# An S4 + mixture-of-experts layer on eight cores: 12 instead of 8 expert chunks ahead of the loop that builds the convolution kernel, 20 instead of 24 inside it

## The chip, the cores and the metric

One Trainium2 chip, 8 cores. Each core takes one batch element (4096 tokens of 1024 channels) and works alone; nothing passes between cores. The metric is the device time of the slowest core in microseconds (us), lower is better.

## The reference, cut to what matters

```python
xn = layernorm(x)                                   # x: 8 x 4096 x 1024
# S4 branch: a long convolution, with a kernel built from 64 complex modes per channel
dtA  = dt[:, None] * A
coef = C * (exp(dtA) - 1.0) / A
kern = 2.0 * einsum('hn,hnl->hl', coef, exp(dtA[:, :, None] * arange(4096))).real
y = irfft(rfft(xn, 8192) * rfft(kern, 8192))[:, :4096]
y = gelu(y + xn * D);  a, g = split(y @ W_out + b_out);  attn = a * sigmoid(g)
# feed-forward branch: 16 experts, each dense over all tokens, two of them weighted in, and a shared one
h  = silu(xn @ We1[e] + be1[e]) * (xn @ We3[e] + be3[e])       # e = 0..15, 1024 -> 512
z  = silu(xn @ ws1 + bs1) * (xn @ ws3 + bs3) @ ws2 + bs2       # shared, 1024 -> 1024
out = x + attn + sum_e combine[e] * (h[e] @ We2[e] + be2[e]) + z
```

## The kernel before, in words

The program is written as phases (`emit_p0` to `emit_p7`); each engine has one instruction stream, in the order in which the code is emitted, and the streams meet only at semaphores. All engines take their work strictly in that order.

- p0, p0b, p1 (lines 205 to 518): layer norm, the transposed activations `xnF` (all 4096 tokens, kept in SBUF), the gate.
- p2 (`emit_p2`, line 575): builds the convolution kernel and its forward FFT. A prologue on VectorE and ScalarE makes powers of exp(dtA) and small tables, which GpSimd stores to `dF8` (lines 824, 826). Then a loop over `NKG = 32` groups of 32 channels (line 865). A group is, in order: VectorE's 18 tensor operations that expand the tables into `Ur, Ui, Vr, Vi` (lines 882 to 899, "table stage"); 64 small matmuls (lines 912, 915), which may start when line 899 is done; then four passes of a two-step FFT (lines 948 and 963 on TensorE, 977 to 987 on ScalarE, 1002 to 1007 on VectorE), whose results GpSimd stores to `dKLOC` (line 1020, 32 small transfers for a group). The single buffer `xbuf` between ScalarE and these stores makes ScalarE's line 986 wait for the stores of the pass before. VectorE's table stage of the next group comes right behind its last FFT operation of this one (line 1007).
- p5 (`p5_chunk`, line 1440), interleaved with p2: the first feed-forward layer. It has 576 units, each one tile of 128 hidden rows by 512 tokens: 8 matmuls with `w1b` (line 1464), 8 with `w3b` (line 1469), a Silu and a copy on ScalarE (lines 1488, 1492), and two 128 KB stores by GpSimd to `dS` and `dH` (lines 1503, 1506). A chunk is 18 units in a row. It uses TensorE, ScalarE and GpSimd and nothing of VectorE. 32 units share one pair of weights; behind unit 31, 63, 95 and so on up to 511 GpSimd issues the weight load for two pairs later (`wload`, line 1419: two transfers, float32 in HBM to bfloat16). ScalarE's line 1488 waits for the stores of two units before.
- Where a chunk stands in the streams is written out by hand: 8 chunks between the prologue and the loop (line 831, "the front" below), and 24 chunks behind groups of the loop (line 1022): the bounds `8 + (g_ * 24) // 32` to `8 + ((g_ + 1) * 24) // 32` give one chunk behind each group except groups 0, 4, 8, ..., 28. So 24 groups have a chunk and 8 have none.
- p3 is the FFT convolution, p4 the output projection, p6 the second feed-forward layer, p7 the final sum. They start when p2 and p5 are done.

The lines that set a group's place relative to a chunk:

```python
for c5 in range(8):                       # 831, the front
    p5_chunk(cx, st5, c5)
...
v.wait_ge(ct.h, pe0g - DPEg + 4)          # 874: VectorE's tables of group g wait for the 64 small matmuls of group g-1
...
t.wait_ge(cv.h, v0 + 18)                  # 905: TensorE's group g waits for its tables
```

Of the kernel before, what the change touches and what calls it, by code (L numbers as in the profile page):

```python
# [574 lines left out]
def emit_p2(cx):  # L575
# [7 lines left out]
    with p2:  # L583
# [244 lines left out]
                        sfb.val += 32  # L828
                    nfb += 1

        for c5 in range(8):
            p5_chunk(cx, st5, c5)

        NKG = 32
# [30 lines left out]
        for g_ in range(NKG):  # L865
# [72 lines left out]
            for it in range(5):  # L938
# [70 lines left out]
                def _(g, it=it):  # L1009
                    if it >= 1:  # L1010
                        b = it - 1
                        g.wait_ge(ca.h, xev_end[b])
                        for par in range(2):
                            for pr in range(4):
# [4 lines left out]
                                         [(256, 64), (128, 2), (1, 128)])  # L1019
                                g.dma_start(out=dst, in_=src).then_inc(sgk.h, 16)  # L1020
                                sgk.val += 16
            for c5 in range(8 + (g_ * 24) // 32, 8 + ((g_ + 1) * 24) // 32):
                p5_chunk(cx, st5, c5)
    p5_close(cx, st5)
    cx.p2_done = True
# [811 lines left out]
```

## Time and profile before

| what | us |
|---|---|
| median of 3 timed runs | 9621.97 (9592.37 to 9808.79) |
| the profiled execution | 9533.02 |
| its span (slowest core, core 2) | 9531.5 |
| spans of the 8 cores | 9454.6 to 9531.5 |
| TensorE busy, of the span | 4568.7 (48%) |
| VectorE busy | 4186.1 (44%) |
| ScalarE busy | 2325.5 (24%) |
| GpSimd busy | 1790.3 (19%) |

Of the span, the front lasts to 1801.5 us and the loop from there to about 4840 us. A busy share is an average over stages that have different limits; "idle before" is the time an engine stood still just ahead of an instruction, with what ended it. The granted clock (PEclk) is a share of 2.4 GHz, so 1.00 is 2.4 GHz and 0.50 is 1.2 GHz; a value between is a stretch that held both.

### The profile page before, as it was taken

The numbers are of one execution on the slowest core, as the hardware profiler recorded it, in microseconds if no ns is written. First come the engines' busy times: TensorE is split into PE (matmuls) and PEld (weight loads), VectorE is DVE, ScalarE is ACT, GpSimd is POOL, SyncE is SP. The second block draws the span as 40 slices with busy tenths as digits, with TensorE's granted clock in tenths as the row PEclk, the third lists the DMA queues.
The fourth block names the chain that finished last, engine by engine and source line by source line (L and its number), as shares of the span: only waits on it lengthen the run. The fifth ranks groups of instructions, "written<-read, shape, count | busy, mean of one in ns | idle before, by whom it ended". The sixth has DMA issues, their size and how long they took to land.

```text
span 9531.5 us, 88093 instructions; the slowest of 8 cores (9454.6 to 9531.5 us)
## 1 busy us (share of the span) xinstructions
PE 4568.7 (48%) x26752; PEld 2612.8 (27%) x26752; DVE 4186.1 (44%) x6602; ACT 2325.5 (24%) x3354; POOL 1790.3 (19%) x3087
## 2 busy tenths in 40 slices
PE   0100069685666755756753333333244355555552
PEld 0100024332333322323321111111111245554452
DVE  7155530244445354444435555555444234444443
ACT  1011023343343434433433333333111000000000
POOL 1000022333333333333322222222000000000000
PEclk9955589787787877878765555555577677887786
DMA  3601223222231321322111111111100655455458
GB/s 137 146 16 28 35 71 88 58 74 52 62 70 52 73 55 46 80 53 62 53 43 27 27 27 27 28 27 28 45 29 19 112 107 103 100 99 99 99 111 210
DMA packets 753014, 637.18 MB, mean 67 GB/s; under 512 B 241089, under 2 KB 653121, under 8 KB 751506
## 3 DMA queue, kind: packets, MB, share of 16 engines
q0 software_dynamic: 173088, 345.61, 14.8%
q1 hardware_dynamic: 475490, 259.72, 12.9%
q10 hardware_dynamic: 103968, 26.22, 1.6%
q8 instruction: 220, 3.60, 0.2%
q14 instruction: 248, 2.03, 0.1%
HBM read 398.38 MB, written 267.52 MB: 70 GB/s over the span
## 4 chain that ended last, share of the span: by engine, by line
PE 32%; DVE 25%; DMA 19%; ACT 9%; issue 7%; POOL 3%; SPq 1%; another core or an unknown queue 1%; DVEq 1%; ACTq 1%; POOLq 0%
PE PS L1464 9%; PE PS L1469 9%; PE PS L1654 9%; DMA p_h<-dH 7%; POOL dKLOC L1020 3%; DMA dH<-p_h 3%; DMA p_w<-we 2%; ACT L1175 2%; DMA dKLOC<-p_xbuf 2%; DMA dP<-p_at 1%; PE PS L1129 1%; DVE p_h L1672 1%; DVEq L188 1%; ACT p_gbuf L1176 1%
## 5 line engine op out<-in xcount | busy, mean ns | idle before, releaser
L1464 PE MATMUL PS<-xnF,p_w 128*128 128x512 bf16 x4608 | 1143.3, 393 | 1030.6 <-ACT p_h L1492 974.9
L1654 PE MATMUL PS<-p_h,p_w 128*128 128x256 bf16 x8192 | 955.7, 282 | 760.9 <-DVE p_h L1678 633.2
L1469 PE MATMUL PS<-xnF,p_w 128*128 128x512 bf16 x4608 | 1097.6, 381 | 0.0
L1654 PEld LDWEIGHTS PS<-p_h,p_w 128*128 128x128 bf16 x8192 | 826.7, 101 | 890.1 <-issue 769.6
L1464 PEld LDWEIGHTS PS<-xnF,p_w 128*128 128x128 bf16 x4608 | 459.3, 101 | 1617.9 <-issue 1117.0
L1002 DVE TENSOR_TENSOR p_tw<-p_gbuf,s_t1r 128x512 bf16<-128x512 bf16 x128 | 54.4, 425 | 1928.9 <-ACT p_gbuf L978 1928.9
L1672 DVE SCALAR_TENSOR_TENSOR p_h<-p_h,sb_be_t,p_s 128x256 bf16<-128x256 bf16 x1024 | 495.7, 484 | 852.1 <-DMA p_h<-dH 758.0
L1020 POOL DMA_DIRECT2D dKLOC<-p_xbuf x1024 | 599.8, 770 | 993.6 <-ACT p_xbuf L987 979.3
L1155 PE MATMUL PS<-s_i1a,p_ybuf 128*128 128x256 bf16 x512 | 208.2, 407 | 1011.8 <-DVE p_ybuf L1227 1011.8
L1488 ACT ACTIVATE p_s<-PS,sb_be_t 128x512 bf16<-128x512 f32 x512 | 351.8, 687 | 1246.3 <-DMA dH<-p_h 802.4
L1469 PEld LDWEIGHTS PS<-xnF,p_w 128*128 128x128 bf16 x4608 | 454.7, 99 | 557.5 <-issue 24.7
L1503 POOL DMA_DIRECT2D dS<-p_s x576 | 334.4, 581 | 1309.4 <-ACT p_h L1492 1285.5
L1110 POOL DMA_DIRECT2D p_k<-dKLOC x512 | 314.0, 620 | 1100.7 <-DVE p_tw L1237 1038.2
L1360 PE MATMUL PS<-p_yg,p_wo 128*128 128x512 bf16 x1024 | 246.0, 398 | 399.8 <-DVE p_yg L1332 394.1
L1492 ACT ACTIVATE p_h<-PS 128x512 bf16<-128x512 f32 x576 | 342.5, 595 | 384.5 <-PE PS L1469 384.4
L1155 PEld LDWEIGHTS PS<-s_i1a,p_ybuf 128*128 128x128 bf16 x512 | 70.2, 137 | 1089.3 <-issue 1064.4
L1208 DVE TENSOR_TENSOR p_tw<-p_gbuf,s_t1r 128x512 bf16<-128x512 bf16 x128 | 54.5, 426 | 677.6 <-ACT p_gbuf L1176 677.6
L1506 POOL DMA_DIRECT2D dH<-p_h x576 | 333.7, 579 | 30.5 <-issue 27.9
L1703 POOL DMA_DIRECT2D dM<-p_m x16 | 14.2, 887 | 1673.2 <-DVE p_m L1687 1425.1
L1189 ACT ACTIVATE p_hbuf<-PS 128x512 bf16<-128x512 f32 x128 | 76.4, 597 | 956.2 <-PE PS L1157 925.8
L963 PE MATMUL PS<-p_grb,s_s2wr 128*128 128x256 bf16 x256 | 74.0, 391 | 457.7 <-ACT p_xbuf L987 346.1
L1360 PEld LDWEIGHTS PS<-p_yg,p_wo 128*128 128x128 bf16 x1024 | 100.2, 101 | 546.0 <-issue 447.9
(255 smaller groups left out, 7805.6 us busy)
## 6 DMA issues: line engine op xcount, KB each, us to landing
dS<-p_s POOLq DMA_DIRECT2D x576, 128.0 KB, 2.4
dH<-p_h POOLq DMA_DIRECT2D x576, 128.0 KB, 2.6
p_s<-dS SPq DMA_DIRECT2D x256, 256.0 KB, 3.1
p_h<-dH SPq DMA_DIRECT2D x256, 256.0 KB, 3.9
p_w<-we POOLq DMA_DIRECT2D x48, 1024.0 KB, 11.8
p_x<-x SPq DMA_DIRECT2D x64, 512.0 KB, 5.6
dKLOC<-p_xbuf POOLq DMA_DIRECT2D x1024, 32.0 KB, 2.1
p_k<-dKLOC POOLq DMA_DIRECT2D x512, 64.0 KB, 2.2
```

The lines of the kernel that those rows point to most:

```text
L1020: g.dma_start(out=dst, in_=src).then_inc(sgk.h, 16)
L1110: g.dma_start(out=dst, in_=src).then_inc(skb[bt % 2].h, 16)
L1155: t.matmul(og, ybuf[:, pr * 128:pr * 128 + 128], cx.cst["i1a"][:], start=(pr % 2 == 0), stop=False)
L1360: ins = t.matmul(bank, wo[:, hc * 2048 + oc * 128: hc * 2048 + oc * 128 + 128], ygb[:, hc * 512:hc * 512 + 512], start=(hc == 0), stop=(hc ...
L1464: ins = t.matmul(b1, w1b[u % 2][:, dc * 512 + ic * 128: dc * 512 + ic * 128 + 128], cx.xnF[:, dc * L + ts * 512: dc * L + ts * 512 + 512], ...
L1469: ins = t.matmul(b3, w3b[u % 2][:, dc * 512 + ic * 128: dc * 512 + ic * 128 + 128], cx.xnF[:, dc * L + ts * 512: dc * L + ts * 512 + 512], ...
L1488: ins = s.activation(s1b[n % 2][:], b1, AF.Silu, bias=bcol, scale=1.0)
L1492: ins = s.activation(h3b[n % 2][:], b3, AF.Copy)
L1503: g.dma_start(out=dst, in_=s1b[n % 2][:]).then_inc(sht[n % 2].h, 16)
L1506: g.dma_start(out=dst, in_=h3b[n % 2][:]).then_inc(sht[n % 2].h, 16)
L1654: ins = t.matmul(og, wsrc[:, ic * H + dc * 128: ic * H + dc * 128 + 128], buf[:, ic * 256:ic * 256 + 256], start=False, stop=(e == 16 and ...
L1672: vw(); vo(v.scalar_tensor_tensor(hstr[e % 4][:, sl], hstr[e % 4][:, sl], bcol[:, 0:1], sstr[e % 4][:, sl], ALU.add, ALU.mult))
```

## The change

Two bounds are changed. The front gets 12 chunks instead of 8 (chunks 8 to 11 come to it), and the loop spreads 20 chunks over its 32 groups instead of 24. A group now has a chunk unless its number, divided by 8, leaves 0, 2 or 5: 20 groups with a chunk, 12 without, and never two without in a row. All arithmetic, all tiles and the order of the 576 units are the same. The weight loads behind units 159 and 191 now fall in the front.

```diff
-        for c5 in range(8):
+        for c5 in range(12):
             p5_chunk(cx, st5, c5)
...
-            for c5 in range(8 + (g_ * 24) // 32, 8 + ((g_ + 1) * 24) // 32):
+            for c5 in range(12 + (g_ * 20) // 32, 12 + ((g_ + 1) * 20) // 32):
                 p5_chunk(cx, st5, c5)
```

TensorE at the end of the eighth chunk; L900 is the jump into the loop's block, L1448 the jump into the block of a further chunk. Before:

```order
L1464 MATMUL PS<-xnF,p_w 128x512 x8
L1469 MATMUL PS<-xnF,p_w 128x512 x8
L900 UNCONDITIONAL_BRANCH
L912 MATMUL PS<-p_Ur,p_Vr 64x64
L915 MATMUL PS<-p_Ui,p_Vi 64x64
```

With the change, at the same place:

```order
L1464 MATMUL PS<-xnF,p_w 128x512 x8
L1469 MATMUL PS<-xnF,p_w 128x512 x8
L1448 UNCONDITIONAL_BRANCH
L1464 MATMUL PS<-xnF,p_w 128x512 x8
L1469 MATMUL PS<-xnF,p_w 128x512 x8
```

The first small matmul of group 0 now stands behind 72 more units of 16 matmuls (4 chunks).

ScalarE behind the last FFT pass of group 2 (`p_xbuf` is that pass's result, `p_s` and `p_h` belong to a chunk, `p_km` and `p_gbuf` to the next group). Before:

```order
L986 ACTIVATE p_xbuf<-PS 128x512
L987 ACTIVATE p_xbuf<-PS 128x512
L1474 UNCONDITIONAL_BRANCH
L1488 ACTIVATE p_s<-PS,sb_be_t 128x512
L1492 ACTIVATE p_h<-PS 128x512
```

With the change:

```order
L986 ACTIVATE p_xbuf<-PS 128x512
L987 ACTIVATE p_xbuf<-PS 128x512
L921 UNCONDITIONAL_BRANCH
L930 ACTIVATE p_km<-PS 64x512 x4
L968 UNCONDITIONAL_BRANCH
L977 ACTIVATE p_gbuf<-PS 128x512
L978 ACTIVATE p_gbuf<-PS 128x512
```

Between groups 2 and 3 there is no chunk any more; GpSimd and TensorE show the same. On VectorE and SyncE no instruction has moved.

## Rows read from the trace of the kernel before

**Rows 1.** The page's costliest groups: line engine op | busy, mean ns | idle before, releaser.
```profile
L1464 PE MATMUL PS<-xnF,p_w 128*128 128x512 bf16 x4608 | 1143.3, 393 | 1030.6 <-ACT p_h L1492 974.9
L1002 DVE TENSOR_TENSOR p_tw<-p_gbuf,s_t1r 128x512 bf16<-128x512 bf16 x128 | 54.4, 425 | 1928.9 <-ACT p_gbuf L978 1928.9
```

**Rows 2.** Timeline of TensorE: starts of groups 0, 1 and 2 of the loop.
```profile
1801.50 0.22 PE L912 MATMUL PS<-p_Ur,p_Vr 128*64 128x64 bf16 x1
...
1868.86 0.23 PE L912 MATMUL PS<-p_Ur,p_Vr 128*64 128x64 bf16 x1 [32.89 <-DVE p_Vi L899]
...
1968.48 0.22 PE L912 MATMUL PS<-p_Ur,p_Vr 128*64 128x64 bf16 x1
```

**Rows 3.** Waits in the loop, 1801.5 to 4840 us: us in total, times, longest.
```profile
PE PS L912 <- DVE p_Vi L899: 263.4, 8, 33.1
ACT p_xbuf L986 <- DMA dKLOC<-p_xbuf: 265.6, 64, 6.5
ACT L986 <- DMA dKLOC<-p_xbuf: 212.2, 32, 8.0
```

**Rows 4.** Timeline of VectorE, group 2: first and last of 18 table operations.
```profile
1998.28 2.28 DVE L882 TENSOR_TENSOR p_tA<-p2c_pr,p2c_wr 64x2048 bf16<-64x2048 bf16 x1
...
2033.54 1.22 DVE L899 TENSOR_TENSOR p_Vi<-p_tA,p_tB 64x2048 bf16<-64x2048 bf16 x1
```

**Rows 5.** Timeline of TensorE in the front: starts of two units in a row.
```profile
1585.75 1.89 PE L1464 MATMUL PS<-xnF,p_w 128*128 128x512 bf16 x8
...
1589.20 1.89 PE L1464 MATMUL PS<-xnF,p_w 128*128 128x512 bf16 x8
```

**Rows 6.** Windows, chunks 1 to 7 of the front.
```profile
1530.00:1592.70 62.70, 62.70 (x293) 28.43 (x291) 0.00 (x0) 24.29 (x37) 19.30 (x36) 1.00 0.23 78
1592.70:1664.40 71.70, 63.87 (x289) 28.44 (x288) 0.00 (x0) 24.07 (x37) 21.16 (x38) 0.95 0.40 96
1664.40:1726.60 62.20, 62.20 (x289) 28.18 (x288) 0.00 (x0) 24.30 (x37) 19.29 (x36) 1.00 0.22 76
...
sum 481.70, PE 444.09 PEld 198.76 DVE 0.00 ACT 169.28 POOL 142.55; mean PE 63.44 PEld 28.39 DVE 0.00 ACT 24.18 POOL 20.36
```

**Rows 7.** Timeline around a weight load in the front: GpSimd's issue, ScalarE's wait.
```profile
1735.97 1.82 POOL L1419 DMA_DIRECT2D p_w<-we  x2
...
1757.26 0.69 ACT L1488 ACTIVATE p_s<-PS,sb_be_t 128x512 bf16<-128x512 f32 x1 [15.97 <-DMA dH<-p_h]
```

**Rows 8.** Windows, the 8 groups without a chunk: start:end length, busy, PEclk, DMA share.
```profile
1801.50:1868.90 67.40, 13.90 (x114) 8.28 (x114) 44.90 (x42) 20.21 (x27) 19.80 (x34) 0.53 0.09 20
...
sum 533.50, PE 110.41 PEld 66.59 DVE 359.19 ACT 161.66 POOL 158.54; mean PE 13.80 PEld 8.32 DVE 44.90 ACT 20.21 POOL 19.82
```

**Rows 9.** Windows, 5 groups with a chunk that follow one without.
```profile
1868.90:1968.50 99.60, 78.14 (x401) 37.84 (x401) 44.90 (x42) 42.74 (x62) 38.87 (x68) 0.82 0.22 62
...
sum 500.10, PE 393.78 PEld 190.01 DVE 224.51 ACT 212.19 POOL 187.08; mean PE 78.76 PEld 38.00 DVE 44.90 ACT 42.44 POOL 37.42
```

**Rows 10.** Windows, 9 groups with a chunk that follow one with a chunk.
```profile
1968.50:2067.30 98.80, 77.07 (x401) 36.54 (x400) 44.90 (x42) 43.45 (x63) 38.11 (x68) 0.84 0.33 82
...
sum 891.30, PE 693.74 PEld 328.86 DVE 404.11 ACT 391.06 POOL 347.77; mean PE 77.08 PEld 36.54 DVE 44.90 ACT 43.45 POOL 38.64
```

**Rows 11.** Windows, the 9 groups in which a weight load shows.
```profile
2067.30:2178.60 111.30, 80.12 (x402) 37.23 (x402) 44.90 (x42) 43.12 (x63) 39.94 (x70) 0.82 0.33 74
...
2344.50:2460.10 115.60, 78.64 (x401) 36.91 (x400) 44.91 (x42) 43.23 (x63) 39.91 (x70) 0.81 0.31 71
...
sum 1011.30, PE 716.31 PEld 337.05 DVE 404.11 ACT 389.03 POOL 354.66; mean PE 79.59 PEld 37.45 DVE 44.90 ACT 43.23 POOL 39.41
```

**Rows 12.** Timeline where the front gets going: ScalarE, and GpSimd's last prologue store.
```profile
1268.27 0.69 ACT L1488 ACTIVATE p_s<-PS,sb_be_t 128x512 bf16<-128x512 f32 x1 [440.09 <-DMA dH<-p_h]
...
1259.85 0.54 POOL L826 DMA_DIRECT2D dF<-p_tbi  x1
1260.37 0.59 POOL L1503 DMA_DIRECT2D dS<-p_s  x1
```

## The prediction

> **What bounds the kernel now.** I read the page first. In its costliest groups the reader is to see two large idle times that belong to the same stage: TensorE stands still 974.9 us ahead of line 1464 until ScalarE's line 1492, and VectorE 1928.9 us ahead of line 1002 [rows 1]. Neither engine is full; what matters is which waits for which in each part of p2. So I went to the timeline of TensorE and took the starts of the loop's groups: 1801.50, 1868.86, 1968.48 us [rows 2]. Group 0 has no chunk and lasts 67.4 us; group 1 has one and lasts 99.6 us. The rows ahead of the starts say why. Group 1 starts after TensorE has stood still for 32.89 us, released by line 899, the last table operation. Group 2 starts with no idle time: TensorE came straight from its chunk. The waits of the whole loop agree: line 912 waited for line 899 in 8 places, 263.4 us in all, one for each group without a chunk [rows 3].
>
> So a group has two stages. First comes the FFT stage, a chain through TensorE, ScalarE, VectorE and the `dKLOC` stores. Then VectorE builds the next tables, from 1998.28 to 2033.54 + 1.22 = 2034.8 us, that is 36.5 us [rows 4], while TensorE, ScalarE and GpSimd either run a chunk or do nothing for the loop. A chunk is longer than the tables: two units in a row start 3.45 us apart [rows 5], so 18 of them take 62.1 us, and a chunk's window in the front is 62.2 us [rows 6]. With a chunk the chunk is the bound, without it VectorE is. In the loop, about half of every chunk is therefore free. In the front VectorE has nothing to do at all: busy 0.00 us over chunks 1 to 7 [rows 6]. There a chunk costs all of its time. This is the whole question of this change: it moves four chunks from where they are half hidden to where nothing hides them.
>
> **What the front gains in length.** The windows of chunks 1 to 7 sum to 481.7 us [rows 6]. Seven chunks at 62.2 us, the window of one without a load, are 435.4 us. The rest, 46.3 us, belongs to four weight loads, issued behind units 31, 63, 95 and 127: 11.6 us each. The rows around the last of them show the mechanism: the load is issued at 1735.97 us, and ScalarE's line 1488 then waits 15.97 us for the `dH` store of two units before, which shares the DMA engines with the load [rows 7]. Chunks 8 to 11 bring 4 x 62.2 = 248.8 us and two loads (behind units 159 and 191) at 11.6 us, 23.2 us. The front becomes longer by 272.0 us. All of it lies on the path, since group 0's first small matmul stands behind it on TensorE and VectorE's tables of group 1 wait for that matmul. ScalarE (24.3 us busy of 62.2) and GpSimd (19.3 us) keep up in the front as they do now, with the instructions and DMAs of the four chunks counted in these windows.
>
> **What the loop loses in length.** The 8 groups without a chunk sum to 533.5 us, 66.7 us each [rows 8]. For groups with a chunk and no visible load there are two kinds: behind a group without a chunk 500.1 / 5 = 100.0 us [rows 9], behind a group with one 891.3 / 9 = 99.0 us [rows 10]. Before, the loop has 8 of the first kind (one behind each chunkless group) and 16 of the second: 800.2 + 1584.5 = 2384.7 us. After, 12 and 8: 1200.2 + 792.3 = 1992.5 us. (One of these stands for the tail of the last group, the same in both.) That is 392.2 us less, and four more chunkless groups at 66.7 us give back 266.8 us. The saving is 125.4 us, some 31 us for a chunk.
>
> **The loads that leave the loop.** 9 groups show one: 1011.3 / 9 = 112.4 us, 13.3 us above the 99.0 us [rows 11]. The loop issues 12, so three are hidden; among them, by its place, is the load behind unit 159: it is issued two units before chunk 8 ends, and the next group lasts 98.8 us [rows 10], no longer than its kind. The load behind unit 191 is the one in group 3, 111.3 us [rows 11], 12.3 us above. So of the two loads that move to the front, one was free in the loop and one cost 12.3 us. Each costs 11.6 us in the front, as counted above. The ten left sit at the same units of the same chunks, and what they hide in (the group behind) is there in both orders.
>
> **The sum.** +272.0 - 125.4 - 12.3 = +134.3 us. On the profiled execution (9533.0 us, of which 9531.5 us is the span) that is 9667 us. The median of the timed runs stands 89 us above the profiled execution, and the change touches nothing of what may set them apart, so I add the sum to the median: 9622 + 134 = 9756 us, 1.4% slower. A measurement of this kernel can tell about 2% (192 us) from no change, so this would be within it.
>
> **The bounds.** The front's load: the nearest rows go from 71.7 - 62.2 = 9.5 us to the 16.6 us of the dearest group with a load in the loop (115.6 - 99.0) [rows 6, 11]; two of them, 19 to 33 us. What leaves the loop with two loads: from nothing (both hidden) to twice 16.6 = 33 us. Everything else has been seen in its own place. Low: 248.8 + 19 - 125.4 - 33 = +109. High: 248.8 + 33 - 125.4 - 0 = +156. I take 134, since each load is placed by its unit.
>
> **A rule that would make the front dearer.** The windows of the fifth and seventh chunk, without a load, have a granted clock of 1.00, 2.4 GHz, while all eight cores are in this stage; the sixth, with a load, has 0.95, for TensorE stood still in it [rows 6]. The Trainium skill, "TensorE: Matmul & The Clock Gate", Part 1, says that when three cores of a die run dense matmuls, a current limiter takes that die to 13/16 of the clock and holds it there. The row of the seventh chunk does not agree: it comes after some 400 us of the front and has 1.00. By the rule the four chunks would last 16/13 as long, an estimate of 57 us more.
>
> **The rivals.**
> (a) *A longer dense front is granted less clock.* What has held for 480 us might not hold for 750. If the four added chunks ran at the loop's mean clock of 0.82 in groups with a chunk [rows 9] in place of 1.00, they would take 248.8 / 0.82 = 303 us, +55 us, in all +189 us, 9811 us. Against it: the 0.82 comes with the FFT stage's gaps, and the front's seventh chunk is as fast as its fifth, 62.2 and 62.7 us [rows 6]. The page's rule above would bring this case about. Chance 0.05.
> (b) *The front has cover (faster).* Ahead of the front there is idle time: ScalarE waited 440.09 us ahead of its third Silu [rows 12], because GpSimd reaches the first `dS` store only behind the prologue's last table store at 1259.85 us. If anything let the chunks run up to that point, the added 272.0 us would cost nothing and the loop would keep its saving: -138 us, 9484 us, 1.4% faster. It decides at one point: whether GpSimd takes a chunk's stores ahead of line 826. Its stream is in order and the change adds the chunks behind the eight, so it doesn't. Chance 0.02.
> (c) *A chunk in the loop costs more than its 31 us, through its stores.* The `dKLOC` waits of line 986 are 265.6 + 212.2 = 477.8 us in 32 groups, 14.9 us a group [rows 3], and could shrink where no chunk's stores stand ahead of them. At the full 14.9 us in the four additional groups behind a chunkless one: 134 - 60 = +74 us, 9696 us. For it: the stores share GpSimd and its queue. Against it: groups that today follow a chunkless one are 1.0 us longer, not shorter [rows 9, 10]. Chance 0.05.
> (d) *A chunkless group in the new pattern is longer than today's.* In the new pattern most have a chunk on both sides, as now, so the 66.7 us should stand. If instead the loop gave back nothing, since VectorE's stages bound all groups, the price is all of +272 us, 9894 us, 2.8% slower. Against it: the 32.3 us between the two kinds of group in the rows. Chance 0.03.
>
> The forecast has the remaining 0.85.
>
> **How the numbers follow.** The likeliest case gives 9756 us. Its range by the bounds, from the lowest timed run (9592 + 109 = 9701) to the median with the high bound (9622 + 156 = 9778), is narrow; runs of this kernel differ by more, 9592 to 9809. I go down to 9690, which takes in (c), and up to 9850, which takes in (a) and a median that falls somewhat higher among its runs. Slower by over 2% (above 9814 us) comes from (d), half of (a), which ends at this border, and a little of the forecast for the spread of runs: 0.08. Faster by over 2%: 0.01, from (b). The rest, 0.91, is within 2%.
>
> **What would show each step right or wrong.** In the profile after, group 0's first small matmul (line 912) should start at about 1801.5 + 272 = 2073 us, with the added chunks at a granted clock of 1.00 and ScalarE waits of some 16 us behind units 159 and 191. If it starts much later, (a) holds; if not later than today, (b). The loop, from that start to the last matmul of line 1469, should last some 138 us less. Line 912 should wait for line 899 in 12 places, 33 us each, 395 us in all in place of 263.4. Chunkless groups should last 66 to 68 us, the others 98 to 101 us without a load. If these lengths change, (c) or (d) holds. p3 and all later phases should be as long as now, shifted by 134 us; a change there would be one that I haven't seen.

## The result, and the profile after

| | before | after |
|---|---|---|
| median of 23 timed runs each, us | 9670.69 (9510.65 to 9808.79) | 9842.19 (9649.90 to 10023.59) |
| ratio to before | | 1.0161, 95% interval 1.0106 to 1.0216 |
| the profiled execution, us | 9533.02 | 9756.89 |
| core 2, span, us | 9531.5 | 9662.8 |
| all cores, spans, us | 9454.6 to 9531.5 | 9602.5 to 9755.3 |

The change makes the kernel 1.6% slower; 1.4%, 134 us, was forecast. The interval ends at 2.2%, so a step of just over 2% is not excluded. The medians here and below take in every timed execution, and the ratio with its interval only those in which neither die fell clearly behind for lack of TensorE clock. The profiled execution of after has less TensorE clock on some cores in some stages (last section), so the two traces are compared on core 2, whose expert matmuls stand 216 ns apart in both.

The windows of core 2 after (length; busy time of TensorE, its weight loads, VectorE, ScalarE, GpSimd; granted clock, DMA share). Chunks are counted from 0: chunk 10 with a load, chunk 11 without one, the whole front from chunk 1 on, the loop and the rest.

```profile
1934.30:2009.10 74.80, 64.44 (x289) 28.59 (x288) 0.00 (x0) 24.06 (x37) 21.16 (x38) 0.93 0.42 92
...
2009.10:2071.40 62.30, 62.30 (x290) 28.11 (x288) 0.00 (x0) 24.29 (x37) 19.30 (x36) 1.00 0.22 77
...
1317.10:2071.40 754.30, 698.16 (x3170) 312.71 (x3168) 0.00 (x0) 266.06 (x407) 223.49 (x408) 0.96 0.33 86
...
2071.40:4976.00 2904.60, 1737.89 (x9345) 849.82 (x9344) 1402.08 (x1326) 1102.58 (x1572) 1004.97 (x1764) 0.75 0.22 55
4976.00:9662.00 4686.00, 2045.22 (x13185) 1406.91 (x13184) 2076.65 (x4387) 806.17 (x1171) 468.14 (x741) 0.67 0.34 68
```

The same stretches before, loop and rest:

```profile
1801.50:4840.00 3038.50, 1991.54 (x10497) 959.35 (x10496) 1402.11 (x1326) 1197.52 (x1721) 1086.10 (x1912) 0.78 0.24 60
4840.00:9531.00 4691.00, 2041.93 (x13184) 1403.77 (x13184) 2076.48 (x4387) 806.12 (x1171) 468.10 (x741) 0.67 0.33 68
```

Group 0 starts at 2071.4 us in place of 1801.5 us [rows 2], 269.9 us later, and VectorE is again busy for 0.00 us in the front. (The windows from chunk 1 on grew by 754.3 - 481.7 = 272.6 us [rows 6]; chunk 1 itself began 2.7 us earlier.) The loop lasts 2904.6 us in place of 3038.5 us: 133.9 us less. The rest is the same within 5 us, with VectorE's 2076 us of work in both. That is the whole difference of core 2, 131.3 us of span.

The timeline of TensorE after shows group 0 straight behind the last expert matmuls, as [rows 2] did:

```profile
2069.55 1.89 PE L1469 MATMUL PS<-xnF,p_w 128*128 128x512 bf16 x8
2071.38 0.22 PE L912 MATMUL PS<-p_Ur,p_Vr 128*64 128x64 bf16 x1
```

The windows of the loop after: the 12 groups without a chunk (group 10 and the sum), 9 groups with a chunk behind such a group, and 3 behind a group with one. They answer to [rows 8, 9, 10].

```profile
2961.60:3039.70 78.10, 14.43 (x113) 8.94 (x113) 44.89 (x42) 21.96 (x30) 20.89 (x36) 0.53 0.20 39
...
sum 811.90, PE 160.64 PEld 98.21 DVE 538.79 ACT 244.58 POOL 238.92; mean PE 13.39 PEld 8.18 DVE 44.90 ACT 20.38 POOL 19.91
...
sum 902.70, PE 705.78 PEld 341.00 DVE 404.10 ACT 383.85 POOL 333.11; mean PE 78.42 PEld 37.89 DVE 44.90 ACT 42.65 POOL 37.01
...
sum 297.70, PE 231.01 PEld 109.59 DVE 134.69 ACT 130.36 POOL 118.39; mean PE 77.00 PEld 36.53 DVE 44.90 ACT 43.45 POOL 39.46
```

Eleven of the chunkless groups last (811.9 - 78.1) / 11 = 66.7 us, as before. Group 10 has 78.1 us: ScalarE's work on the last units of the chunk ahead, which stands in its stream ahead of the group's own, waited 15.44 us for a store issued behind a weight load. Load traffic in the FFT stage by itself does not lengthen a group: the one at 3972.4 us has a DMA share of 0.32 and lasts 66.5 us.

```profile
2970.89 0.69 ACT L1488 ACTIVATE p_s<-PS,sb_be_t 128x512 bf16<-128x512 f32 x1 [15.44 <-DMA dH<-p_h]
```
```profile
3972.40:4038.90 66.50, 13.04 (x113) 7.98 (x112) 44.90 (x42) 20.21 (x27) 19.84 (x34) 0.56 0.32 54
```

Groups with a chunk and no visible load last 100.3 us behind a chunkless one and 99.2 us behind another with a chunk. No kind of group has changed its length; there are only more short ones. And the wait that the prediction counted, with those of line 986 (us, times, longest):

```profile
PE PS L912 <- DVE p_Vi L899: 395.1, 12, 33.0
ACT p_xbuf L986 <- DMA dKLOC<-p_xbuf: 264.3, 64, 6.5
ACT L986 <- DMA dKLOC<-p_xbuf: 212.3, 32, 7.2
```

### The profile page after: what moved, and what is told of

It reads as the page before. It is cut to its first block, busy times and chain, and to the rows that moved or that the text cites. A ratio compares the mean times of both kernels' runs of the same rounds, so it can differ in the third digit from the quotient of the medians.

```text
span 9755.3 us, 88093 instructions; the slowest of 8 cores (9602.5 to 9755.3 us)
## 1 busy us (share of the span) xinstructions
PE 4774.8 (49%) x26752; PEld 2719.2 (28%) x26752; DVE 4186.5 (43%) x6602; ACT 2327.9 (24%) x3354; POOL 1790.2 (18%) x3087
## 4 chain that ended last, share of the span: by engine, by line
PE 36%; DVE 25%; DMA 16%; ACT 9%; issue 7%; POOL 3%; another core or an unknown queue 1%; SPq 1%; DVEq 1%; ACTq 1%; POOLq 0%
PE PS L1654 11%; PE PS L1464 9%; PE PS L1469 9%; DMA p_h<-dH 5%; DMA dH<-p_h 3%; POOL dKLOC L1020 3%; PE PS L1360 2%; DMA p_w<-we 2%; ACT L1175 2%; DMA dKLOC<-p_xbuf 2%; PE PS L1129 1%; DMA p_x<-x 1%; DVEq L188 1%; ACT p_gbuf L1176 1%
## 5 line engine op out<-in xcount | busy, mean ns | idle before, releaser
L1654 PE MATMUL PS<-p_h,p_w 128*128 128x256 bf16 x8192 | 1120.4, 312 | 667.4 <-DVE p_h L1678 551.4
L1654 PEld LDWEIGHTS PS<-p_h,p_w 128*128 128x128 bf16 x8192 | 908.1, 111 | 879.9 <-issue 676.7
L1360 PE MATMUL PS<-p_yg,p_wo 128*128 128x512 bf16 x1024 | 272.3, 437 | 391.0 <-DVE p_yg L1332 390.6
L912 PE MATMUL PS<-p_Ur,p_Vr 128*64 128x64 bf16 x1024 | 93.9, 214 | 454.7 <-DVE p_Vi L899 394.8
```

Of the source, the lines that this page charges most:

```text
L1360: ins = t.matmul(bank, wo[:, hc * 2048 + oc * 128: hc * 2048 + oc * 128 + 128], ygb[:, hc * 512:hc * 512 + 512], start=(hc == 0), stop=(hc ...
L1654: ins = t.matmul(og, wsrc[:, ic * H + dc * 128: ic * H + dc * 128 + 128], buf[:, ic * 256:ic * 256 + 256], start=False, stop=(e == 16 and ...
```

## The experiments

"Last expert matmul" is the start of the last matmul of line 1469, the end of the loop (4839 us before, 4976 us after, core 2). It is read on cores whose expert matmuls stand 216 ns apart, except where the text says otherwise. Such cores of one execution differ among themselves: 4832 to 4841 us before, 4676 to 4701 us in e6. A difference of some 10 us therefore says little. Timed medians stand beside those of the kernel before on the same chip; the experiments ran on four chips (e1 to e4, e5 to e8, e9 and e10, e11 and e12), and the trace of the kernel before is one trace, the same for all.

**The other direction and further in the same.** The bounds are changed as in the diff of the change, with F chunks ahead and 32 - F in the loop.

```diff
-for c5 in range(8):                                             # F = 0, 16 and 4
...
-for c5 in range(8 + (g_ * 24) // 32, 8 + ((g_ + 1) * 24) // 32):
+for c5 in range(F):
...
+for c5 in range(F + (g_ * (32 - F)) // 32, F + ((g_ + 1) * (32 - F)) // 32):
```

> No chunk in the front, one behind each of the 32 groups. Cover theory (a chunk costs 62.2 us in the front and some 31 us more than an empty place in the loop): group 0's first small matmul right behind its tables at about 1313 us in place of 1801.5; the loop 32 x 99.0 + 16 loads at some 10 us = 3330 us; last expert matmul at about 4640 us, 200 us earlier than before (4839), the whole 2.1% faster than before. Rival (the loop fills up: ScalarE, GpSimd and the store queue become the bound when no group is free of a chunk): groups grow beyond 105 us on average and the gain stays under 60 us.

Measured: core 2 has group 0 at 1319.5 us and the last expert matmul at 4645.0 us, 194 us earlier than before. Median 9509.5 us (4 runs) beside 9699.7 (7). With a chunk behind every group, a group without a visible load still lasts 98.9 us:

```profile
1420.60:1519.50 98.90, 77.42 (x401) 36.53 (x400) 44.91 (x42) 41.45 (x60) 38.59 (x68) 0.84 0.27 68
```

The loop does not fill up.

> 16 chunks in the front, 16 in the loop. Cover theory: front + 8 x 62.2 + 5 loads x 11.6 = +556 us, group 0 at about 2350 us; loop 16 x 66.7 + 16 x 100.0 + 7 loads x 10 = 2737 us; last expert matmul at about 5087 us, +248 us to before, no more than twice the 136 us that 4 chunks cost. Rival (a long dense front is granted less clock as such): matmuls of the front's last chunks further apart than 216 ns on all cores, and more than +300 us.

Measured, core 6: group 0 at 2360.1 us, last expert matmul at 5115.2 us, 281 us later than that core before (4834.0). This is 33 us more than forecast, and a little over twice the 136 us of four chunks, which the expectation gave as the most. Group 0 came 10 us and the last expert matmul 28 us behind the times of the expectation; the loop is 18 us longer, the groups as long as forecast but for those with loads. The clock did not follow the front's length in this execution: six cores had full clock, or nearly, through 1000 us of dense matmuls (granted 0.95 to 0.96 with the stalls of the loads, as the short front has), while cores 2 and 3 had 0.80. First core 6, then core 3:

```profile
1330.00:2360.00 1030.00, 944.05 (x4225) 425.18 (x4310) 0.00 (x0) 362.27 (x554) 304.79 (x555) 0.96 0.33 86
```
```profile
1330.00:2527.00 1197.00, 1146.23 (x4315) 471.17 (x4314) 0.00 (x0) 363.49 (x554) 304.29 (x556) 0.80 0.27 74
```

> 4 chunks in the front, 28 in the loop: the change made the other way. Cover theory: front -4 x 62.2 - 2 loads x 11.6 = -272 us, group 0 at about 1530 us; loop 4 x 66.7 + 4 x 100.0 + 24 x 99.0 + 14 loads x 10 = 3183 us; last expert matmul at about 4713 us, 126 us earlier than before, nearly the mirror of the change. Rival (the loop of before has a best filling, so both directions cost): no earlier than 4820 us.

Inconclusive: in this execution all eight cores had less clock in parts of the loop, and their last expert matmuls came at 4906 to 4998 us. Core 2's first group without a chunk had 66.3 us, its next, with one, 100.4. So the kernel ran once more, on another chip.

> The same kernel as e10, whose cores all ran with less clock in parts of the loop. On cores whose expert matmuls stand 216 ns apart throughout: group 0 at about 1535 us and the last expert matmul at about 4713 us, 126 us earlier than before. Rival (both directions cost): no earlier than 4820 us on such cores.

Measured: 216 ns on all cores, group 0 at 1530.5 us, last expert matmul at 4723.6 us on core 2 and 4721.0 to 4734.7 on all: 116 us earlier than before (126 forecast), nearly the mirror of the change's +136.

**Take the cover away.** Both kernels with the 18 table operations cut to 64x128 elements (the tables for 30 of 32 channels are left out, so the output is not the layer's), so that VectorE has nearly nothing to do while a chunk runs.

```diff
-bview = lambda t_: ap(BM[t_], 0, [(256, 64), (8, 32), (0, 8), (1, 8)])
+bview = lambda t_: ap(BM[t_], 0, [(256, 64), (8, 2), (0, 8), (1, 8)])
...                                                              # the other views alike
-vw(); vo(v.tensor_tensor(Ur[0:64, :], tCv, tDv, ALU.subtract))
+vw(); vo(v.tensor_tensor(Ur[0:64, 0:128], tCv, tDv, ALU.subtract))
...                                                              # Ui, Vr, Vi alike
```

> The kernel before with the 18 table operations of a group cut to 64x128 elements (the tables for 30 of 32 channels are left out). Cover theory: chunkless groups fall from 66.7 to some 34 us, groups with a chunk stay at 99 to 100 us; the loop is some 8 x 33 = 264 us shorter. Rival (the tables are not what a chunk hides behind; a chunkless group is short because GpSimd's stores are fewer): both kinds of group change by the same amount.

> The changed kernel with the same cut tables (left out for 30 of 32 channels). Cover theory: with nothing to hide behind, a chunk costs the same in the loop as in the front, and the changed kernel ends its last expert matmul within 15 us of e3, where with full tables it is 136 us later. Rival (the front costs more by itself: loads, clock, stores): it stays later by 100 us or more.

Measured, e3 on core 6: groups 0 and 1, without and with a chunk:

```profile
1813.70:1855.40 41.70, 12.72 (x113) 7.86 (x112) 14.90 (x42) 20.21 (x27) 15.12 (x26) 0.60 0.13 29
1855.40:1955.10 99.70, 78.90 (x395) 38.29 (x402) 14.90 (x42) 42.74 (x62) 43.54 (x76) 0.81 0.23 63
```

VectorE's busy time of a group falls from 44.90 to 14.90 us. The chunkless group falls with it, from 67.4 to 41.7 us (34 forecast: the 18 short operations still take 36.5 - 30.0 = 6.5 us); the group with a chunk stays at 99.7 us. The loop of core 6 is 203 us shorter, not the 264 us of the expectation, which is these same eight groups at 25 us instead of 33. The last expert matmul is at 4645.6 us in e3 (4651.3 on core 7), and in e4 between 4664.1 and 4668.6 us on cores 0 to 5. The change that costs 136 us with full tables costs some 17 us without them, give or take the 5 to 10 us between cores; "within 15 us" was forecast, 100 us or more by the rival. The size fits the groups: without tables a chunk costs 99.7 - 41.7 = 58.0 us in the loop and 62.2 us in the front, which is 17 us for four (an estimate from these rows). This settles what the chunk hid behind.

**More units in front, but every group covered.** 224 units ahead of the loop, 11 behind each group.

```diff
+for c5 in range(14):
+    p5_chunk(cx, st5, 16 * c5, 16 * c5 + 16)                     # from unit, to unit
...
+p5_chunk(cx, st5, 224 + 11 * g_, 224 + 11 * g_ + 11)             # behind group g_
```

> 224 units ahead of the loop (8 more than the changed kernel's 216) and 11 units behind every one of the 32 groups; a group's 11 units last 38 us, just over the 36.5 us of the tables. Cover theory (what counts is not how many units stand in the front but how many groups have no cover): front ends at 1319.8 + 206 x 3.45 + 7 loads x 11.6 = 2112 us; a group lasts 99.0 - 7 x 3.45 = 74.8 us, 32 of them 2394 us and 9 loads some 80 us more; last expert matmul at about 4587 us, 250 us earlier than before and 390 us earlier than the changed kernel. Rival (units in the front are dear as such, 31 us for 18): the last expert matmul no earlier than before, at 4840 to 4990 us.

Measured: core 2 has group 0 at 2099.3 us, the last expert matmul at 4598.0 us (4577 to 4601 on all cores). Its group 1, without a load:

```profile
2175.70:2249.90 74.20, 52.91 (x290) 25.62 (x290) 44.90 (x42) 34.53 (x49) 30.61 (x54) 0.82 0.20 57
```

74.2 us against 74.8 forecast (4598 us against 4587 at the end of the loop), and no wait of line 912 for line 899 among the loop's waits. So the front can be longer than the changed kernel's and the kernel 378 us faster to this point. Median 9431.2 us (6 runs) beside 9707.2 (7).

**The load term.** The weight loads are cut into 16 pieces, one behind each of 16 units, in the kernel before, in the changed one, and with e5.

```diff
-if k == 31 and u + 2 < 18:
-    g.wait_ge(ct5.h, 64 * (u + 1))
-    st["wload"](g, u + 2)                     # two transfers of 1024 KB
+if 1 <= u <= 16 and k < 16:
+    if k == 0:
+        g.wait_ge(ct5.h, 64 * u)
+    st["wload"](g, u + 1, k)                  # the k-th of 16 pieces, 128 rows x 512
```

> The kernel before with each weight load cut into 16 transfers of 128 rows x 512, one behind each of the next 16 units, in place of two of 1024 KB at once. Theory of the load term (the stores of two units stand in the queue behind 2 MB of weights): the 11.6 us stalls go, 4 in the front and 9 in the loop, 166 us in all; group 0 at about 1755 us, last expert matmul at about 4675 us, line 1488's longest wait for a store under 6 us. Rival (the weights' bandwidth is the limit): units behind a load get slower one by one and the sum stays within 30 us of before.

> The changed kernel with the same split loads. If loads add next to nothing to the cost of the change, it ends its last expert matmul 4 x 62.2 - 125.4 = 123 us later than e6 (full loads: 136). Rival (two loads in the front carry a good part of the cost): under 100 us.

> e5 and split loads together. Both theories add: 4587 - 7 x 11.6 - 80 = about 4425 us for the last expert matmul, 410 us earlier than before; the whole some 4% faster than before. Rival (the two gains overlap, since a load's stall could hide under the tables): between 4480 and 4590 us.

Measured, e6: group 0 at 1756.4 us, last expert matmul at 4679.8 us on core 2, 160 us earlier than before (166 forecast). The other cores, all at 216 ns, gained 131 to 162 us, and the mean of the eight is 150 us. ScalarE's waits for the stores, before and then e6 (us, times, longest; L1484 is line 1488 there), lose their long ones:

```profile
ACT p_s L1488 <- DMA dH<-p_h: 403.9, 89, 18.5
```
```profile
ACT p_s L1484 <- DMA dH<-p_h: 278.1, 131, 5.9
```

e7 minus e6: 121 and 97 us on cores 2 and 3, the only ones of e7 with 216 ns throughout; 139 and 112 us on cores 6 and 7, which had 263 ns in the last 250 us of the loop. 123 us was forecast, under 100 us by the rival, so one of the two clean cores stands on either side, their mean of 109 us nearer the forecast. With the loads whole the change cost 136 and 135 us on these two cores. Most of the cost is therefore the chunks'; the share of the loads, 15 to 38 us here against the 11 us forecast, is not settled by two cores. e8: 4438.3 us on core 4, 400 us earlier than this core before (4838.2) and 13 us from the forecast of 4425; median 9301.9 us (4 runs) beside 9707.2. The gains add.

**Fill the other idle time.** TensorE also stands still inside the FFT stage. Its four passes are written as five turns of a loop over `it`. e9 puts one unit behind each of the first four turns, e11 two; both keep the loads in pieces and have fewer units ahead of the loop (160 and 32).

```diff
 g.dma_start(out=dst, in_=src).then_inc(sgk.h, 16)                # the dKLOC stores of a pass
+if it <= 3:
+    p5_chunk(cx, st5, 160 + 13 * g_ + it, 160 + 13 * g_ + it + 1)
...
+p5_chunk(cx, st5, 160 + 13 * g_ + 4, 160 + 13 * g_ + 13)         # behind group g_
```

> e8, but 160 units ahead of the loop, and of 13 units of a group one stands behind each of the first four FFT passes and nine behind the group. Theory: TensorE is idle for some 20 of the FFT stage's 33 us, so a unit there costs less than its 3.45 us; at 1.5 us each a group lasts 67 + 6 = 73 us, the last expert matmul comes at about 1320 + 142 x 3.45 + 32 x 73 = 4146 us, 290 us earlier than e8 (4438). Rival (ScalarE's stream is in order: its Silu waits for the unit's matmuls and holds up the next pass, and table loads are added): a pass is longer by a whole unit and more, 5 us or more each, a group 87 us, the last expert matmul at 4590 us or later, no gain over e8.

> e9 with two units behind each of the first four FFT passes (8 in the FFT stage, 9 behind it, 32 ahead of the loop). In e9 four units in the FFT stage cost nothing (a group lasts 69.4 us, what the chunkless groups last). A pass has 2.8 us of its own matmuls, two units make it 9.7 us against the 8 us that a pass lasts by its stores: the FFT stage gets some 3 us longer a pass, a group 80 us, last expert matmul at 1368 + 32 x 80 = 3930 us, 100 us earlier than e9 (4036 to 4047 on the cores with full clock). Rival (ScalarE's in-order waits add up with two units): a group of 90 us and more, last expert matmul at 4250 us or later, slower than e9.

Measured, e9: 4035.5 us on core 2, better than forecast; a group lasts about 69 us, what [rows 8] gives for one with no unit at all and 3 us more. Nearly all of a group's 13 units is hidden. Median 8863.5 us (4 runs) beside 9706.8 (7). e11: 3779.4 us on core 7, again better than forecast. One group of each, e9 and e11:

```profile
2162.30:2230.80 68.50, 56.32 (x316) 27.71 (x322) 44.90 (x42) 40.77 (x57) 39.68 (x71) 0.95 0.44 92
```
```profile
1516.40:1592.50 76.10, 70.40 (x384) 34.71 (x384) 44.90 (x42) 46.15 (x64) 43.70 (x79) 0.93 0.46 102
```

In e11 TensorE is busy for 70.4 of 76.1 us; it is nearly full, and by its busy time it is now the bound. Median 8527.7 us (4 runs) beside 9567.5: ratio 0.883, interval 0.8755 to 0.8904. This version computes the same outputs as both kernels.

## Why the prediction was right

- *What bounds the kernel now* held. A group is an FFT stage and then the longer of tables and chunk. e3 and e4 take the tables away and the change's cost with them; e5 keeps the long front, covers the tables everywhere, and the cost turns into a gain.
- *What the front gains in length*: 272.0 us forecast, 269.9 measured. The two loads in it cost (74.1 + 74.8 - 2 x 62.2) = 24.5 us, 23.2 forecast.
- *What the loop loses in length*, with *the loads*: 137.7 us forecast, 133.9 measured. Load groups were 790.1 / 7 = 112.9 us, 112.4 before [rows 11]; eight of ten loads showed (seven groups and group 10), as forecast.
- *The sum*: +134.3 forecast; +136.4 us at the last expert matmul of core 2 (4839.4 to 4975.8), +131.3 us in its span. Cores 0, 1 and 3, also at 216 ns, moved by 127, 129 and 135 us there. That core 2 is within 3 us of the sum is partly luck.
- *The signs*: chunk 11 lasts 62.3 us at a granted clock of 1.00. ScalarE waited 13.1 and 15.3 us behind units 159 and 191, some 16 forecast. p3, p4 and p6 of core 2 kept their lengths within 8 us.
- *The time*: 9842 us is 86 us above the forecast's 9756 and only 8 us inside the range. 49 us of this is the base: I took 9622 us, the median of three runs, and 23 runs gave 9671. The other 37 us is that the median moved by 171.5 us and not by 134; the full-clock cores of the traces do not show this part at the end of the loop, and no run splits it. So the mechanism was right and the ratio holds the forecast's 1.014, but that the median fell within the range is owed to the margin that was added for rival (a) and for the spread of runs.
- Rival (a): the clock does fall, but nothing shows that the length of the front does it. e3, with the old front of 8 chunks, had two pairs of cores with less clock in it; the changed kernel had one, e5, with 224 units, none. These are single executions. The mean clocks on record agree: some pair of cores lies 0.006 or more below the full level (0.718 after, 0.722 before) in 21 of 27 executions of the changed kernel and in 21 of 27 of the kernel before that were timed with the experiments. Rival (b): group 0 came later by the whole of the added front. Rival (c): line 986's waits were 477.8 us and are 476.6 us, so a chunk's stores don't hold up the FFT passes. Rival (d): chunkless groups kept their 66.7 us.

One sentence ahead of the prediction has to be put right: a granted clock between 0.50 and 1.00 is not always a stretch that held both levels. The last section shows one of 0.81 with evenly spaced matmuls.

The sign of this step could have been used: if a chunk is cheap in the loop, the edit to make is the opposite one, and e1 gives it. The forecasts for e9 and e11 were too cautious. I took a unit inside an FFT pass at 1.5 us; with four of them a group is 3 us longer, with eight 9 us ((3779.4 - 1367.0) / 32 = 75.4 us), by then with TensorE nearly full.

## What to carry to other kernels

Work that an idle engine can do is free only where another engine holds the stage. So count, for each place where a block could stand, how long the engine beside it is busy, and give every such place just enough; the number of blocks ahead of the loop says nothing by itself. A cheap test of what hides what is to shorten the suspected cover and see whether the difference between the two placements goes. When all places behind a stage are filled, look inside the stage: here the waits of four FFT passes took eight units for about 9 us a group, where eight units in the front take 27.6 us.

## What the runs showed of the hardware

Some cores have less TensorE clock than others in parts of a run, and they come in pairs. After, cores 4 and 5 have it in the front and half of the loop, cores 6 and 7 late: from 7100 to 7600 us, mostly p4, they are granted 0.63 and core 2 0.68, and from 7600 to 9300 us, in p6, 0.71 and 0.70 against 0.79. A chunk of the front on core 4, and the front on core 6 of the same die at the same time:

```profile
1575.00:1650.60 75.60, 75.60 (x290) 31.31 (x289) 0.00 (x0) 24.40 (x37) 19.37 (x36) 0.81 0.18 63
```
```profile
1350.00:2070.00 720.00, 654.92 (x2929) 295.00 (x2988) 0.00 (x0) 250.04 (x383) 212.35 (x386) 0.96 0.34 86
```

The chunk takes 75.6 us in place of 62.2 us; groups of 8 matmuls start 2.10 us apart on core 4, one after the other alike, and 1.73 us apart on core 2. So 0.81 is a level of its own here (263 ns a matmul in place of 216), not a mean of stretches at 1.2 and 2.4 GHz. The Trainium skill ("TensorE: Matmul & The Clock Gate", Part 1) has a clock of 13/16 = 0.81 for dense matmuls on three cores of a die. The value agrees. That it takes the whole die does not: here one pair of a die had 0.81 while the other had 0.96, as much as the full clock leaves with the stalls of the loads (0.95 for a chunk with one in [rows 6]). Which pair has it, and when, differed from run to run of the same kernel (e10 and e12, on two chips: all four pairs in the loop, then none), and no run here says what decides.

Less clock in the loop cost less than it seems at the end: cores 4 and 5 after had their last expert matmul at 5188.9 and 5184.8 us, over 200 us behind the others, but their span exceeds core 2's by only 87 and 32 us. Their p6 (from the first matmul of line 1654) took 1744 and 1724 us, core 2's 1874 us. In core 2's windows of p3, p4 and p6, p6 has the highest DMA share (0.11, 0.08, 0.56); that cores which enter it later find more bandwidth is a guess that was not tried.
